# Turning the softmax probabilities by a transposing transfer in place of TensorE

## The diff under test

One transposing transfer, issued by ScalarE right behind the exponential, turns all blocks of a unit from one SBUF buffer to the other. TensorE's turning products and VectorE's two copies go, with the semaphores between them. The transposing loads of Q, one for every four slots, move from SyncE to ScalarE, so that all transposing transfers are in one queue. ScalarE's next exponential into a buffer waits for the transfer that read it, and TensorE's products with V wait for the transfer.

```diff
@@ scalar engine
+            def load_q(m):
+                e.wait_ge(d_qst[m % 2], 16 * (m // 2 + 1))
+                if m >= 3:
+                    e.wait_ge(p_s, 4 * (m - 2))
+                e.dma_start(ql[m % 3], q_scr[m].rearrange("h t d -> (h t) d"),
+                            transpose=True).then_inc(d_ql[m % 3], 16)
 
             def exps(u):
                 e.wait_ge(v_mx, u.n + 1)
                 if u.n >= 2:
                     e.wait_ge(v_rl, u.n - 1)
-                    e.wait_ge(p_pT, u.n - 1)
-                    if NINE[u.n - 1] > 0:
-                        e.wait_ge(p_pB, NINE[u.n - 1])
+                    e.wait_ge(d_pT[u.n % 2], 16 * (u.n // 2))
                 e.activation(p_bf[u.n % 2][:, 0:u.win], PBIG[:, 0:u.win],
                              AF.Exp, bias=smx(u, 0), accum_out=smx(u, 1)
                              ).then_inc(a_exp, 1)
+
+            def turn_probs(u):
+                e.wait_ge(a_exp, u.n + 1)
+                if u.n == 1:
+                    for p in range(4):
+                        e.wait_ge(d_gst[p], 16 * GK * NT // 4)
+                if u.n >= 2:
+                    e.wait_ge(p_pv, u.n - 1)
+                e.dma_start(heads(pTs[u.n % 2][:, 0:u.win]),
+                            p_bf[u.n % 2][:, 0:u.win],
+                            transpose=True).then_inc(d_pT[u.n % 2], 16)
...
             for n in range(NS):
...
                 if n + 1 < NS:
                     exps(UNITS[n + 1])
+                    turn_probs(UNITS[n + 1])
                 if n >= 1:
                     gate_square(UNITS[n - 1])
+                if n % 4 == 1 and 3 <= n // 4 + 2 < GK * NT:
+                    load_q(n // 4 + 2)
                 e.wait_ge(p_up, n + 1)
@@ sync engine: load_qg(m), with Q's and G's load, becomes load_g(m), with G's alone
-                e.dma_start(ql[m % 3], q_scr[m].rearrange("h t d -> (h t) d"),
-                            transpose=True).then_inc(d_ql[m % 3], 16)
@@ vector engine
-            def evict_pT(u):
-                e.wait_ge(p_pT, u.n + 1)
-                if u.n >= 2:
-                    e.wait_ge(p_pv, u.n - 1)
-                e.tensor_copy(pTs[u.n % 2][:, 0:128 * u.na],
-                              pb16(3)[:, 0:128 * u.na]).then_inc(v_pT, 1)
-
-            def evict_pB(u):
-                e.wait_ge(p_pB, NINE[u.n + 1])
-                e.tensor_copy(pTs[u.n % 2][:, 1024:1152],
-                              pb16(4)[:, 512:640]).then_inc(v_pB, 1)
@@ tensor engine
-            def prob_T(u):
-                if u.n >= 1:
-                    e.wait_ge(v_pT, u.n)
-                transposes(pb16(3), p_bf[u.n % 2], u.na).then_inc(p_pT, 1)
-
-            def prob_T9(u):
-                e.wait_ge(v_w, u.n)
-                e.transpose(pb16(4)[:, 512:640], p_bf[u.n % 2][:, 1024:1152],
-                            IDENT).then_inc(p_pB, 1)
-
             def values(u):
-                e.wait_ge(v_pT, u.n + 1)
-                if u.wt == 9:
-                    e.wait_ge(v_pB, NINE[u.n + 1])
+                e.wait_ge(d_pT[u.n % 2], 16 * (u.n // 2 + 1))
...
-                e.wait_ge(a_exp, n + 1)
                 if n + 1 < NS:
                     scores(UNITS[n + 1])
-                prob_T(u)
...
-                if u.wt == 9:
-                    prob_T9(u)
```

More of the change, by code:

```diff
@@ L78, in __init__ @@
         self.win = 128 * self.wt
-        self.na = min(self.wt, 8)
 UNITS = [Unit(n) for n in range(NS)]
-NINE = [0]
-for _u in UNITS:
-    NINE.append(NINE[-1] + (_u.wt == 9))
 def bfly_of(slot):
@@ L256, in build_program @@
         d_ql, d_gl = sems("d_ql", 3), sems("d_gl", 3)
-        d_s = sems("d_s", 2)
+        d_s, d_pT = sems("d_s", 2), sems("d_pT", 2)
         d_w1, d_w3 = sems("d_w1", 3), sems("d_w3", 3)
@@ L273, in build_program @@
             sem, ("v_ab", "v_y", "v_kq", "p_kqT", "v_kqT"))
-        p_s, v_mk, v_mx, a_exp, v_rl, p_pT, v_pT, p_pB, v_pB, p_pv = map(
-            sem, ("p_s", "v_mk", "v_mx", "a_exp", "v_rl", "p_pT", "v_pT", "p_pB",
-                  "v_pB", "p_pv"))
+        p_s, v_mk, v_mx, a_exp, v_rl, p_pv = map(
+            sem, ("p_s", "v_mk", "v_mx", "a_exp", "v_rl", "p_pv"))
         v_w, a_gs, g_rv, g_rw, v_fin = map(
@@ L363, in store_g, with load_g @@
                 e.dma_start(g_scr[m], gst[m % 4]).then_inc(d_gst[m % 4], 16)
-            def load_qg(m):
-                e.wait_ge(d_qst[m % 2], 16 * (m // 2 + 1))
+            def load_g(m):
                 e.wait_ge(d_gst[m % 4], 16 * (m // 4 + 1))
                 if m >= 3:
-                    e.wait_ge(p_s, 4 * (m - 2))
                     e.wait_ge(v_w, 4 * (m - 2))
-                e.dma_start(ql[m % 3], q_scr[m].rearrange("h t d -> (h t) d"),
-                            transpose=True).then_inc(d_ql[m % 3], 16)
                 e.dma_start(gl[m % 3], g_scr[m]).then_inc(d_gl[m % 3], 16)
@@ L381, in run_sync @@
                 if 40 <= m < 43:
-                    load_qg(m - 40)
+                    load_g(m - 40)
             def store_w2(k, r):
@@ L418, in run_sync @@
                 if n % 4 == 1 and 3 <= m + 2 < GK * NT:
-                    load_qg(m + 2)
+                    load_g(m + 2)
                 if n >= 1:
@@ L784, in run_vector @@
                     neg_max(UNITS[n + 1])
-                evict_pT(u)
                 if n >= 1:
@@ L793, in run_vector @@
                     butterfly(*bfly_of(n), 0)
-                if u.wt == 9:
-                    evict_pB(u)
                 e.wait_ge(a_th, n + 1)
@@ L897, in run_scalar @@
                     normalise(n + 2)
+                if 60 <= n < 63:
+                    load_q(n - 60)
                 if n == NP + LAG:
                     exps(UNITS[0])
+                    turn_probs(UNITS[0])
                 if n >= LAG + 1:
```

## The program it belongs to

```python
xn = layernorm(x)                                # per core: 2048 rows x 2048
q, k = rope(rmsnorm(xn @ Wq)), rope(rmsnorm(xn @ Wk))   # 16 heads, 4 KV heads, width 128
v, g = xn @ Wv, xn @ Wg
scores = (q * log_pos * scaler) @ k.T / sqrt(128)
mask = (ki <= qi) & (qi - ki <= 1024)
p = softmax(where(mask, scores, -1e30))
y = p @ v
s = rmsnorm(y * silu(g)) * gn_weight
hidden = fwht(silu(xn @ W1.T) * (xn @ W3.T))     # 8192 wide, Hadamard transform
out = x + s * silu(hidden @ W2.T)
```

## Where the time went without the edit

| of the profiled span | value |
|---|---|
| TensorE busy | 3557.7 us, 98% |
| VectorE busy | 1827.1 us, 50% |
| ScalarE busy | 870.7 us, 24% |
| turning products in the chain that ended last (L937) | 3% |
| mean of one butterfly half (VectorE, L713) | 1222 ns |
| mean of the hidden product (VectorE, L806) | 688 ns |
| mean of the tanh (ScalarE, L912) | 597 ns |
| traffic by the hardware queue | 164624 packets, 227.80 MB, 22.3% of the DMA engines |

### One profiled run, no edit

One profiled execution on the slowest core, in us unless ns is written; L12 is line 12 of the kernel. 1 busy time (PEld: TensorE's weight loads), 2 busy tenths in 40 slices (PEclk: granted clock), 3 DMA queues, 4 the chain that ended last, 5 costly groups with the idle time before them and its releaser, 6 DMA issues.

```text
span 3630.9 us, 57890 instructions; the slowest of 8 cores (3628.1 to 3630.9 us)
## 1 busy us (share of the span) xinstructions
PE 3557.7 (98%) x19160; PEld 1741.6 (48%) x19456; DVE 1827.1 (50%) x3201; ACT 870.7 (24%) x2357; POOL 475.5 (13%) x813
## 2 busy tenths in 40 slices
PE   5999999999999999999999999999999999999998
PEld 3544444445554455554455554455554444444443
DVE  4633333567777677776667776677550111101111
ACT  3422222233333223332233332233220000000000
POOL 2322221110010101001110010110001111001110
PEclk8999999999999999999999999999999999999999
DMA  7544423454554654545554454554418544844441
GB/s 199 104 74 86 84 59 71 77 99 89 96 97 89 105 102 94 95 90 104 105 98 89 91 102 91 102 108 79 98 40 271 152 128 132 256 146 139 128 139 47
DMA packets 207027, 395.13 MB, mean 109 GB/s; under 512 B 84496, under 2 KB 141968, under 8 KB 190352
## 3 DMA queue, kind: packets, MB, share of 16 engines
q0 software_dynamic: 42112, 163.60, 27.0%
q1 hardware_dynamic: 164624, 227.80, 22.3%
HBM read 395.53 MB, written 109.05 MB: 139 GB/s over the span
## 4 chain that ended last, share of the span: by engine, by line
PE 97%; DMA 1%; issue 1%; DVE 0%; ACT 0%; POOL 0%; SPq 0%; DVEq 0%; POOLq 0%; ACTq 0%
PE PBIG L932 94%; PE PBIG L937 3%; DMA xtr<-x 1%; DMA wR<-wk 0%; PE PBIG L1014 0%; DVE ST L612 0%; ACT xnb L828 0%; POOL ST L476 0%; ACT sqj L844 0%; DVE gf L816 0%; DVE xr L818 0%; DVE tB L636 0%; POOL wR L465 0%; ACT gf L927 0%; DVE ST L616 0%
## 5 line engine op out<-in xcount | busy, mean ns | idle before, releaser
L932 PE MATMUL PBIG<-xnT,w3T 128*128 128x512 bf16 x4057 | 922.9, 379 | 2.1
L932 PE MATMUL PBIG<-xnT,w1T 128*128 128x512 bf16 x3907 | 895.8, 379 | 9.7
L932 PEld LDWEIGHTS PBIG<-xnT,w3T 128*128 128x128 bf16 x4096 | 397.6, 98 | 468.5
L932 PEld LDWEIGHTS PBIG<-xnT,w1T 128*128 128x128 bf16 x4096 | 389.7, 98 | 423.3
L932 PE MATMUL PBIG<-wR,xnT 128*128 128x512 bf16 x2504 | 554.0, 381 | 3.3 <-issue 0.4
L869 ACT ACTIVATE p_bf<-PBIG,ST 128x1152 bf16<-128x1152 f32 (+8 forms) x256 | 250.9, 980 | 947.1 <-DVE ST L731 947.0
L816 DVE TENSOR_TENSOR gf<-gf,sl 128x512 f32<-128x512 f32 x64 | 44.3, 692 | 787.3 <-ACT gf L927 787.3
L932 PEld LDWEIGHTS PBIG<-wR,xnT 128*128 128x128 bf16 x2560 | 250.6, 98 | 300.8 <-issue 4.9
L806 DVE TENSOR_TENSOR hidb<-t,PBIG 128x512 bf16<-128x512 f32 x256 | 176.1, 688 | 317.1 <-PE PBIG L932 313.2
L731 DVE TENSOR_REDUCE ST<-PBIG 128x1 f32<-128x1152 f32 (+8 forms) x256 | 270.8, 1058 | 26.7 <-DVE PBIG L727 0.7
L884 ACT ACTIVATE w2x<-PBIG 128x512 bf16<-128x512 f32 x256 | 152.2, 595 | 354.2 <-PE PBIG L932 348.7
(11 more groups left out here) (75 smaller groups left out, 2921.9 us busy)
## 6 DMA issues: line engine op xcount, KB each, us to landing
w1T<-w POOLq DMA_DIRECT2D x64, 512.0 KB, 6.1
w3T<-w POOLq DMA_DIRECT2D x64, 512.0 KB, 7.7
w2x<-w POOLq DMA_DIRECT2D x32, 1024.0 KB, 10.1
hid_scr<-hidb SPq DMA_DIRECT2D x128, 256.0 KB, 6.2
w2pp<-w2x SPq DMA_DIRECT2D x128, 256.0 KB, 3.2
ring<-w2pp SPq DMA_DIRECT2D x32, 1024.0 KB, 6.4
ringv<-w2pp SPq DMA_DIRECT2D x32, 1024.0 KB, 6.3
hpx<-hid_scr SPq DMA_DIRECT2D x8, 2048.0 KB, 16.3
```

Of the source, the lines that this page charges most:

```text
L932: return e.matmul(o, l, r, start=s, stop=st, skip_group_check=True)
```

## On the chip

New time over old: 1.0099, so slower.

The changed kernel is slower: the ratio of its time to that of before is 1.0099, with a 95% interval of 1.0082 to 1.0117. The two runs behind it took 3666.3 and 3670.7 us, against 3632.6 us before. The profiled execution took 3670.7 us.

What follows compares the result with a forecast made beforehand. TensorE was taken to bound the middle stage unless the loop of ScalarE and VectorE became slower, as in nine-block slots with a butterfly. 61 - 18 + 40 - 32 gave 51 us slower, 3684 us, range 3580 to 3795.

Steps and rivals of the forecast that it cites:

- What the relief was worth: Middle stage, TensorE: removing 1,728 turns of 0.055 us each was worth about 95 us, 0.5 us per nine-block unit.
- That the issue stands in a loop of ScalarE and VectorE: Middle stage: mask-to-mask loop in program order takes 7.2 us plus the issue, 9.2 in all, against 8.83 now.
- The issue's length: ScalarE's hold in issuing the probabilities' transfer: 1.26 us if it does not grow, 2.84 by size, 2.0 estimated.
- the 61 us: Some 110 slots with nine blocks and a butterfly: the loop costs 0.56 us more in each.
- The counts in the sum: Middle stage slots: some 110 with nine blocks and a butterfly, 18 without a butterfly, 128 shorter units.
- recover 18 us: The 18 slots with nine blocks and no butterfly gain 18 us back.
- 50 - 20 + 40 - 32: Forecast's own sum was 61 - 18 + 40 - 32; the minus 32 is 0.25 us of TensorE in 128 shorter units.
- 3585 us: Case that the issue does not grow: loop 8.5 us, TensorE the limit in most slots, half of 95 us arrives.
- 40 us for this: Q's 32 load issues on ScalarE beside nine-block units, 1.26 us each, add 40 us.
- Late landings: Q's transfer landed in 5.8 us median, 10.9 at most; the probabilities' should mostly fit some 12 us before value products.

## Review

### Why the prediction was right in the figure and wrong in one step

**Measured outcome and cause.** The forecast was 51 us slower; it became about 36 us slower, 0.99% (0.82 to 1.17%). The main cause is that ScalarE's time in issuing transfers stands in its program order between the exponential and the tanh. With the same transfers issued by SyncE the kernel took 3567 us, against 3666 to 3671 with ScalarE and 3632.6 before. TensorE's new waits, 42.0 us for the tanh's product and 27.1 us for the Hadamard eviction on the slowest core, were then gone. That move took away 101 of the 133 us that the changed kernel stands above one without any transfer of the probabilities; the other 32 us remain with the traffic.

**What the relief was worth.** Forecast 95 us, from 1,728 turns of 0.055 us. With the turns left out and nothing in their place, so that V meets unturned probabilities at the same cost in TensorE, the kernel took 3535.9 us, 97 us less than before. This term was right.

**That the issue stands in a loop of ScalarE and VectorE.** Right in kind. Exponential, issue, gate square, tanh, tanh product, butterfly and hidden product follow one another, and TensorE waits at two points for them. One point, the Hadamard product that waits for the eviction behind the tanh, was not in the forecast; TensorE waited 27 us there.

**The issue's length: the step that failed.** The forecast took 2.0 us for up to nine blocks, between 1.26 and 2.84. Measured were 1.30 us in the median for all units and 1.32 for those of nine blocks, and 1.10 us with a single block: the length hardly depends on the size. So the 61 us that the forecast gave to ordinary slots with nine blocks do not exist. In the one shown the slot became shorter, 8.33 us from mask to mask against 8.83, and TensorE's waits for these two engines in slots without a Q load and without a long issue are 5 us altogether.

**The counts in the sum.** The forecast had 110 slots with nine blocks and a butterfly, and 18 with nine blocks and none that recover 18 us. By the kernel's own table of slots it is 89 and 39, and such a slot can recover only its turns, 0.5 us. With these the forecast's own costs give 50 - 20 + 40 - 32 = 38 us slower in place of 51, and so even nearer to the 36 us measured; since the 50 us of it are not there, that too is chance.

**Why the kernel is slower although the issue does not grow.** The forecast said that it would then take 3585 us. A kernel with only one block in each transfer came near that, 3597.0 us. Four things separate it, or the forecast, from the changed kernel.
- Slots with a second issue. Q's load doubles ScalarE's issue time in them, and they hold 47 of the 69 us of waits for the tanh's product and the eviction. With Q's load alone moved behind the tanh the kernel took 3605.3 to 3640.3 us, some 60 us less in the median, at the same traffic. The forecast had 40 us for this, the nearest of its costs to the truth. Q's issue does not do it alone: with Q's load on ScalarE and no transfer of the probabilities, TensorE did not wait at all in this stage. The issue of the probabilities alone before the tanh still left 29 us of these waits on one core.
- Long issues. 50 of 256 took over 1.6 us, up to 5.77, and slots with one but without a Q load hold 17 us of the waits. With one block in each transfer there were 15, up to 3.06. The full traffic is thus what makes them frequent; which transfer holds an issue back no run here tells apart.
- Late landings. The forecast put 5.8 us in the median and 10.9 at most against 12 us of room. The median became 3.9 us, and the maximum 19.9. TensorE waited for landings 1.0 us on the fastest core and 31.6 on the slowest, and as the slowest core is the time, this tail counts in full: 3635.4 against 3669.2 us. A late landing need not have a long issue: the transfer behind a wait of 8.19 us was issued in 1.43 us and landed after 19.5.
- TensorE's clock, which the forecast did not have. After those 8.19 us of idle the granted clock was 0.81 of full in the next 9 us, so part of them was spent at 1.2 in place of 2.4 GHz; waits for the tanh's product did the same on a core that hardly waited for a landing. By the mean granted clocks this cost about 26 us on the slowest core and 19 on the fastest, an estimate. With the waits, 101 us on the slowest core, it nearly makes up the 135 us between its span and that of the kernel without the transfers.

That the figure came out close is luck. Errors offset each other: 61 us for issues that grow with the size, against long issues, late landings and the clock, which were left out. The range, 3580 to 3795 us, held the time.

**Why Q's load had to move along.** The Trainium skill, "DMA: Bandwidth & Descriptors", in "DMA Transpose (X-bar)", says that transposing streams of two queues in flight together can silently corrupt each other. In all kernels with both kinds of transfer here they share one queue, and no run shows the other case. By that rule the move of Q's load to ScalarE's queue belongs to this change. Its price does not: that came from its place before the tanh.

### What to carry to other kernels

A transfer costs the engine that issues it a nearly fixed time, here 1.1 to 1.3 us for a transposing one of one to nine blocks, and at times several times that; place it by what the engine has to do next, not by where its data are made. Sum the engine's program order between the producing instruction and the next one that others wait for, in the slots with the most issues and not in the mean slot. The median landing tells little when 256 landings stand before the slowest of eight cores: look at the maximum against the room.

### What the runs showed of the hardware that was not expected

- A transposing issue from SBUF to SBUF took 1.10 us for 128 columns and 1.32 us (medians) for 1152, so nine times the data cost 0.2 us more of the engine.
- The longest of the 256 issues were longer on SyncE's queue, which also carries the stores, than on ScalarE's: 6.4 to 11.2 us by core against 4.5 to 7.6. The medians were nearly the same, 1.29 and 1.30 us.
- With 229,000 packets more than before, ordinary transfers hardly landed later in the median: the W1 loads took 6.6 us in the median against 6.1, the W3 loads 7.5 against 7.7.
- Short waits came with a lower clock of TensorE too: the core with 1.0 us of landing waits and 70 us of waits for VectorE and ScalarE, none over 4.7 us, had a mean granted clock of 0.991, against 0.996 before.
- Late landings stood beside GpSimd's weight loads, with either engine as the issuer: of the transfers with such a load in flight, or issued less than 1 us later, 58 of 1048 took over 10 us with ScalarE and 55 of 1071 with SyncE, against 8 of 1000 and 0 of 977 of the others. No run moved these loads.
